# Two-layer cross-attention on eight cores: layer 0's scores from two 64-row tiles, softmax scaling in two pieces on two engines

**Profile.** How to read it: one execution, slowest core, us unless ns; L and a number is a source line. 1 busy time by engine, 2 the same in 40 slices (tenths; PEclk the granted TensorE clock), 3 DMA queues, 4 the chain that set the end, 5 groups by cost and what they waited for, 6 DMA issues and landing times.

```text
span 154.2 us, 2736 instructions; the slowest of 8 cores (152.6 to 154.2 us)
## 1 busy us (share of the span) xinstructions
PE 116.3 (75%) x942; PEld 98.3 (64%) x942; DVE 104.1 (68%) x241; ACT 94.1 (61%) x374; POOL 54.8 (36%) x52
## 2 busy tenths in 40 slices
PE   0198999689979899997978996767596497287034
PEld 0037998389967799796967974745495396274011
DVE  0437902199996559659886556949989769962683
ACT  3409969999465776982764126499978947500030
POOL 8721232000899205998022204993000004100500
PEclk9999999969999999999999999999999659855555
DMA  4999999700000000000000000000000000000004
GB/s 114 209 232 245 268 351 213 247 16 0 4 2 0 0 0 4 2 0 0 4 0 0 4 0 0 0 0 2 2 4 0 0 0 4 0 0 0 0 0 136
DMA packets 7628, 7.96 MB, mean 52 GB/s; under 512 B 704, under 2 KB 6976, under 8 KB 7616
## 3 DMA queue, kind: packets, MB, share of 16 engines
q1 hardware_dynamic: 7472, 7.70, 18.2%
q10 hardware_dynamic: 144, 0.10, 0.4%
HBM read 7.28 MB, written 0.52 MB: 51 GB/s over the span
## 4 chain that ended last, share of the span: by engine, by line
DVE 30%; ACT 25%; PE 22%; issue 8%; DMA 7%; SPq 5%; POOL 1%; DVEq 0%; ACTq 0%
ACT pr L776 16%; DMA raw_c<-in_wv 7%; PE bank L403 4%; ACT kbd L712 4%; SPq L366 4%; PE bank L518 3%; DVE lowest L963 3%; PE bank L405 3%; PE bank L404 3%; DVE pT L981 3%; DVE q1s L1009 2%; DVE pr L976 2%; DVE mant L913 2%; DVE attT_lo L1020 2%; DVE xn L953 2%
## 5 line engine op out<-in xcount | busy, mean ns | idle before, releaser
L776 ACT ACTIVATE pr<-bank,lowest 128x77 f32<-128x77 f32 x128 | 39.7, 363 | 8.3 <-DVE lowest L963 8.3
L776 ACT ACTIVATION_READ_ACCUMULATOR pr<-bank,lowest 128x1 f32 x128 | 30.8, 244 | 0.0
L518 PE MATMUL bank<-columns_s,pr 128*77 128x128 f32 x128 | 19.3, 302 | 4.7 <-DVE pr L976 4.3
L1149 POOL TENSOR_TENSOR ve<-mv,eps_s 128x2 f32<-128x2 f32 x8 | 1.9, 241 | 56.1 <-DVE mv L946 56.1
L518 PEld LDWEIGHTS bank<-columns_s,pr 128*77 128x77 f32 x128 | 16.8, 167 | 6.7 <-DVE pr L976 5.3
L963 DVE TENSOR_REDUCE lowest<-bank 128x4 f32<-128x308 f32 x32 | 13.5, 469 | 6.1 <-PE bank L492 5.9
L403 PE MATMUL bank<-Wo_lo,attT_hi 128*128 128x256 f32 x40 | 13.1, 328 | 4.6 <-DVE attT_lo L1020 3.1
L976 DVE TENSOR_TENSOR pr<-pr,inverse 128x616 f32<-128x616 f32 x16 | 15.3, 958 | 0.6
L802 ACT ACTIVATE attT_hi<-bank 128x512 fp32r<-128x512 f32 (+1 forms) x12 | 6.4, 535 | 14.0 <-PE bank L569 4.2
L492 PE MATMUL bank<-kbd,q0s 128*128 128x156 f32 x64 | 10.8, 313 | 3.9 <-ACT q0s L750 2.0
L787 ACT ACTIVATE pT<-bank 77x512 f32<-77x512 f32 x16 | 9.6, 602 | 6.1 <-PE bank L518 6.1
(11 more groups left out here) (134 smaller groups left out, 321.6 us busy)
## 6 DMA issues: line engine op xcount, KB each, us to landing
raw_a<-in_wq SPq DMA_DIRECT2D x5, 256.0 KB, 6.4
raw_b<-in_wk SPq DMA_DIRECT2D x4, 256.0 KB, 8.6
raw_c<-in_wv SPq DMA_DIRECT2D x2, 512.0 KB, 11.3
raw_d<-in_wo SPq DMA_DIRECT2D x1, 1024.0 KB, 14.3
x<-in_x SPq DMA_DIRECT2D x2, 256.0 KB, 6.1
out_x<-x SPq DMA_DIRECT2D x4, 128.0 KB, 2.0
rows_s<-in_rows SPq DMA_DIRECT2D x1, 384.5 KB, 10.4
trig_s<-in_trig SPq DMA_DIRECT2D x1, 260.0 KB, 14.3
```

Source lines behind the costliest of these rows:

```text
L518: last = nc.tensor.transpose(o[0:KEYS, cols(j)], pr[n % PR][:, 4 * c + j, :], idf[:])
L776: last = nc.scalar.activation(pr[n % PR][:, h, :], o[:, (h % 4) * KP:(h % 4) * KP + KEYS], ACT.Exp, bias=lowest[layer][b][:, t, at_h], acc ...
```

**Timings so far.**

| what | before |
|---|---|
| time, median of 3 runs | 157.3 us (156.97 to 158.09) |
| profiled execution | 156.46 us, span 154.2 us on its slowest core (152.6 to 154.2) |
| granted TensorE clock of that core, mean | 0.901 |
| busy PE, DVE, ACT, POOL | 116.3, 104.1, 94.1, 54.8 us |
| chain that ended last | DVE 30%, ACT 25%, PE 22%, issue 8%, DMA 7%, SPq 5%, POOL 1% |

**Computes.**

```python
def attention(x, ctx, Wq, bq, Wk, bk, Wv, bv, Wo, bo, H, D):   # layer 0: H 16, D 64; layer 1: H 16, D 16
    q = (x @ Wq.T + bq).reshape(n, 256, H, D)
    k = (ctx @ Wk.T + bk).reshape(n, 77, H, D)
    v = (ctx @ Wv.T + bv).reshape(n, 77, H, D)
    weights = softmax(einsum('nqhd,nkhd->nqkh', q, k) / sqrt(D), axis=2)
    out = einsum('nqkh,nkhd->nqhd', weights, v)
    return out.reshape(n, 256, H * D) @ Wo.T + bo

# x: (16, 256, 256), ctx: (16, 77, 256)
x = x + attention(layernorm(x), ctx, ..., 16, 64)                  # layer 0
x = x + real(ifft(fft(layernorm(x)) @ w_freq)) + bias
x = x + attention(layernorm(x), ctx, ..., 16, 16)                  # layer 1
x = x + fp8_linear(layernorm(x))
```

**Change tried.** Layer 0's keys are kept as they come, two heads above each other in 64 rows each, and each head's scores are a 64-row matmul; even heads go to one bank and odd heads to the other, alternating. The eviction of a key tile is one instruction on 128 rows where there were two on 64. The reciprocal becomes a step of its own (`inv`), and the multiplication two pieces of four heads: the even pieces on VectorE, the odd on GpSimd. TensorE waits for each piece by itself. The steps keep their order; the copies of the transposed probabilities are renamed (`copy`), with the same engines.

```diff
 def rows0(b, u):
     t, half = u // 2, u % 2
-    for c in range(2):
-        wait_taken(pe, "q0", b, 2 * half + c)
-        o, full = open_bank("rows0", b, (u, c))
-        for j in range(2):
-            m = 4 * half + 2 * c + j
-            wait_taken(pe, "keys0", 0, m)
-            last = nc.tensor.matmul(o[:, cols(j, 2 * KP)], q0s[b][:, m, cols(t)],
-                                    kbd0[:, b, m, :], start=True, stop=True)
-        last.then_inc(full, 1)
+    for m in range(4 * half, 4 * half + 4):
+        wait_taken(pe, "q0", b, m // 2)
+        wait_taken(pe, "keys0", 0, m)
+    sides = [open_bank("rows0", b, (u, c)) for c in range(2)]
+    for j in range(4):
+        for c, (o, full) in enumerate(sides):
+            last = nc.tensor.matmul(o[:, cols(j, KP)], q0s[b][HALF[c], 4 * half + j, cols(t)],
+                                    k0s[HALF[c], b, 4 * half + j, :], start=True, stop=True)
+            if j == 3:
+                last.then_inc(full, 1)

 def turn(layer, b, u):
     n = place("pr", str(layer), b, u)
-    if new(pe, pr_ready, n + 1):
-        pe.wait_ge(pr_ready, n + 1)
     for c in range(2):
+        if new(pe, pr_ready[n % PR][c], n // PR + 1):
+            pe.wait_ge(pr_ready[n % PR][c], n // PR + 1)
         o, full = open_bank(f"turn{layer}", b, (u, c))
...
 def keys0():                                            # ScalarE
     for m in range(PAIRS):
         o, taken = wait_filled(act, "keys0", 0, m)
-        for h, rows in enumerate(HALF):
-            last = nc.scalar.activation(
-                kbd0[rows, :, m, cols(h, KP)], o[rows, 0:CTX].rearrange("p (l k) -> p l k", k=KP),
-                ACT.Identity, bias=bk0_scaled[rows, m:m + 1], scale=float(D0) ** -0.5)
-        last.then_inc(taken, 1)
+        nc.scalar.activation(k0s[:, :, m, :], o[:, 0:CTX].rearrange("p (l k) -> p l k", k=KP), ACT.Identity,
+                             bias=bk0_scaled[:, m:m + 1], scale=float(D0) ** -0.5).then_inc(taken, 1)
...
-def normalise(layer, b, u):                             # VectorE
-    n = place("pr", str(layer), b, u)
+def invert_sums(layer, b, u):                           # VectorE, step inv
     heads = cols(u % 2, UH)
     for c in range(2):
         wait_taken(dve, f"rows{layer}", b, (u, c))
     nc.vector.reciprocal(inverse[layer][b][:, u // 2, heads], sums_s[layer][b][:, u // 2, heads]).then_inc(inverse_ready, 1)
-    if new(dve, inverse_ready, n + 1):
-        dve.wait_ge(inverse_ready, n + 1)
-    nc.vector.tensor_tensor(pr[n % PR][:], pr[n % PR][:],
-                            inverse[layer][b][:, u // 2, heads].unsqueeze(2).to_broadcast([P, UH, KEYS]),
-                            ALU.mult).then_inc(pr_ready, 1)

+def normalise(engine, ops, layer, b, part):             # step p0, p1: part is 2u + c
+    u, c = part // 2, part % 2
+    n, heads = place("pr", str(layer), b, u), slice(UH * (u % 2) + 4 * c, UH * (u % 2) + 4 * c + 4)
+    if new(engine, inverse_ready, n + 1):
+        engine.wait_ge(inverse_ready, n + 1)
+    rows = pr[n % PR][:, 4 * c:4 * c + 4, :]
+    ops.tensor_tensor(rows, rows, inverse[layer][b][:, u // 2, heads].unsqueeze(2).to_broadcast([P, 4, KEYS]),
+                      ALU.mult).then_inc(pr_ready[n % PR][c], 1)

 POOL_ORDER = [
-    ("stats", 0, 0), ("stats", 1, 0), ("weight", 0, "wv0"), ("weight", 1, "wv0"), ("weight", 0, "wk1"),
-    ("weight", 0, "wv1"), ("bias", 0, 0), ("weight", 0, "wo0"), ("expand", 0, 0), ("weight", 0, "wq1"),
-    ("weight", 0, "wo1"), ("bias", 1, 0), ("stats", 0, 1), ("bias", 0, 1), ("stats", 0, 2), ("stats", 1, 1),
-    ("bias", 1, 1), ("expand", 1, 0), ("stats", 1, 2), ("stats", 0, 3), ("bias", 0, 3), ("stats", 1, 3),
+    ("square", 0, 0), ("stats", 0, 0), ("stats", 1, 0), ("weight", 0, "wv0"), ("p0", 0, 1), ("weight", 1, "wv0"),
+    ("p0", 0, 3), ("weight", 0, "wk1"), ("weight", 0, "wv1"), ("p0", 0, 5), ("bias", 0, 0), ("weight", 0, "wo0"),
+    ("p0", 0, 7), ("p0", 1, 1), ("p0", 1, 3), ("expand", 0, 0), ("weight", 0, "wq1"), ("weight", 0, "wo1"),
+    ("p0", 1, 5), ("bias", 1, 0), ("p0", 1, 7), ("stats", 0, 1), ("bias", 0, 1), ("stats", 0, 2), ("stats", 1, 1),
+    ("bias", 1, 1), ("expand", 1, 0), ("p1", 0, 7), ("p1", 0, 3), ("p1", 0, 1), ("stats", 1, 2), ("p1", 0, 5),
+    ("p1", 1, 1), ("p1", 1, 5), ("p1", 1, 3), ("stats", 0, 3), ("p1", 1, 7), ("bias", 0, 3), ("stats", 1, 3),
     ("bias", 1, 3),
 ]
 DVE_ORDER = [
...
-    ("turn0", 0, 3), ("rows0", 1, 1), ("rows0", 1, 2), ("p0", 1, 0), ("p0", 1, 1), ("parts0", 0, 2), ("p0", 1, 2),
...
+    ("rows0", 1, 2), ("inv0", 1, 0), ("p0", 1, 0), ("inv0", 1, 1), ("p0", 1, 2), ("parts0", 0, 2), ("inv0", 1, 2),
+    ("p0", 1, 4), ("copy0", 1, 2), ("parts0", 0, 3), ("add0", 0, 0), ("rows0", 1, 3), ("copy0", 1, 0), ("v1", 0, 0),
...
```

More of the change, by code:

```diff
@@ L85 @@
     ("stats", 1, 0), ("weight", 2, "wq0"), ("weight", 0, "wk0"), ("weight", 1, "wk0"), ("weight", 2, "wk0"),
[7 rows of a table removed]
-    ("turn_x", 0, 1), ("fourier", 0, 0), ("stats", 0, 2), ("parts0", 1, 0), ("parts0", 1, 3), ("norm", 0, 2),
[9 rows of a table removed]
[20 rows of a table added]
 ]
 POOL_ORDER = [
-    ("stats", 0, 0), ("stats", 1, 0), ("weight", 0, "wv0"), ("weight", 1, "wv0"), ("weight", 0, "wk1"),
-    ("weight", 0, "wv1"), ("bias", 0, 0), ("weight", 0, "wo0"), ("expand", 0, 0), ("weight", 0, "wq1"),
-    ("weight", 0, "wo1"), ("bias", 1, 0), ("stats", 0, 1), ("bias", 0, 1), ("stats", 0, 2), ("stats", 1, 1),
-    ("bias", 1, 1), ("expand", 1, 0), ("stats", 1, 2), ("stats", 0, 3), ("bias", 0, 3), ("stats", 1, 3),
+    ("square", 0, 0), ("stats", 0, 0), ("stats", 1, 0), ("weight", 0, "wv0"), ("p0", 0, 1), ("weight", 1, "wv0"),
[4 more added lines that the diff above has]
+    ("p1", 1, 1), ("p1", 1, 5), ("p1", 1, 3), ("stats", 0, 3), ("p1", 1, 7), ("bias", 0, 3), ("stats", 1, 3),
     ("bias", 1, 3),
@@ L227, in build @@
         q0s = each("q0s", [P, PAIRS, TOKENS])
-        kbd0 = sb("kbd0", [P, BATCHES, PAIRS, 2 * KP])
+        k0s = sb("k0s", [P, BATCHES, PAIRS, KP])
         v0s = sb("v0s", [KEYS, BATCHES, HD0])
@@ L298, in build @@
         att_hi, half_used = (sem(n) for n in ("att_hi", "half_used"))
-        lowest_ready, inverse_ready, pr_ready = (sem(n) for n in ("lowest_ready", "inverse_ready", "pr_ready"))
+        lowest_ready, inverse_ready = (sem(n) for n in ("lowest_ready", "inverse_ready"))
+        pr_ready = [sems(f"pr_ready{n}_", 2) for n in range(PR)]
         kbd1_step, kbd1_ready, kbd1_shifted = sem("kbd1_step"), sem("kbd1_ready"), sem("kbd1_shifted")
@@ L345, in earlier, with turned_copy @@
             return None if n < 0 else next(k for k, v in at_place[table].items() if v == n)
-        def pT_copy(engine, layer, b, u, c, copy):
+        def turned_copy(engine, copy, layer, b, part):
+            u, c = part // 2, part % 2
             n = place("pT", str(layer), b, (u, c))
@@ L358, in pT_copy, with add_query_bias @@
             copy(pT[n % PT][:].rearrange("p h t -> p (h t)"), o[0:KEYS, :]).then_inc(taken, 1)
+        def normalise(engine, ops, layer, b, part):
+            u, c = part // 2, part % 2
+            n, heads = place("pr", str(layer), b, u), slice(UH * (u % 2) + 4 * c, UH * (u % 2) + 4 * c + 4)
[4 more added lines that the diff above has]
+                              ALU.mult).then_inc(pr_ready[n % PR][c], 1)
+        def add_query_bias(engine, add, b, u):
+            if b == 1:
+                if new(engine, w8_step, DECODE_STEPS):
+                    engine.wait_ge(w8_step, DECODE_STEPS)
+                if new(engine, ctx_split, 1):
+                    engine.wait_ge(ctx_split, 1)
+            o, taken = wait_filled(engine, "q0", b, u)
+            for j in range(2):
+                m = 2 * u + j
+                last = add(q0s[b][:, m, :], o[:, cols(j, TOKENS)], bq0_s[:, m:m + 1])
+            last.then_inc(taken, 1)
         with nc.Block() as block:
@@ L556, in o0 @@
                             last = nc.tensor.matmul(o[cols(h, D0), cols(j)], v0s[:, b, cols(head, D0)],
-                                                    pT[place("pT", "0", b, (u, j // 2)) % PT][:, 2 * (j % 2) + h, :], start=True, stop=True)
+                                                    pT[place("pT", "0", b, (u, h)) % PT][:, j, :], start=True, stop=True)
                     last.then_inc(full, 1)
@@ L704, in keys0 @@
                 def keys0():
-                    if new(act, zeroed, 1):
-                        act.wait_ge(zeroed, 1)
                     if new(act, bias_scaled, 1):
@@ L739, in x_hi @@
                         nc.scalar.activation(xT[b][0][:, k, :], o[:, 0:TOKENS], ACT.Copy).then_inc(xT_hi, 1)
[L741 to L751, removed]
                 def queries1_hi(b):
@@ L784, in value_bias_copy, with copy, add_bias @@
                         nc.scalar.activation(bv_rows[:, 512 * n:512 * n + width], o[0:KEYS, 0:width], ACT.Copy).then_inc(taken, 1)
-                def turned_copy(layer, b, u):
```

(48 more changed lines are left out.)

**Effect.** Slower: a run takes 2.8% more time than it did.

The kernel got slower: 160.96 us median (160.13 to 161.56, 4 runs) against 157.13 us (155.51 to 158.09, 4 runs), a ratio of 1.0275 as estimated from the runs (of the medians 1.0244), 95% interval 1.0171 to 1.0379. The profiled execution took 161.44 us, with spans of 155.6 to 159.6 us on its cores (152.6 to 154.2 before).

The account below looks back on a forecast made before the run. No single engine was taken to limit the kernel, but a chain of waits passing between ScalarE, VectorE and TensorE. The terms, 2.9 + 0.8 - 2.5 - 0.7, gained 0.5 us: 156.8 us, range 154.0 to 160.0 us.

Parts of the forecast that it names:

- The multiplications: On VectorE: each multiplication halved to 0.48 us, sixteen halves freeing 7.6 us, 0.8 us of it counted on the path.
- the strongest way to slower: GpSimd and VectorE slow each other over products, fourth unit's piece holds TensorE 3 us longer: 160 us; chance of slower 0.30.
- The key evictions: On ScalarE: eight 128-row evictions take 3.2 us where sixteen 64-row ones took 6.46 us; 2.9 us counted as gained.
- GpSimd's queue: Layer 0's end: batch 1's third odd piece, behind expanded keys and weight remainders, ends at 79.0 us; TensorE loses 2.5 us.
- Layer 1: In layer 1 a norm waits behind an odd piece: 0.7 us lost.

**Why the prediction was wrong.**

Forecast was 156.8 us, between 154 and 160 us, and no change; measured was 160.96 us against 157.13 us. The main cause is GpSimd's half of the multiplications: with that alone the median core (of those with a mean granted clock over 0.83) took 157.65 us against 153.25 us for the kernel before, 4.4 us more; with the new scores alone it took 152.5 us, 0.75 us less. With both it was 2.95 us over the kernel before on one chip and 3.55 us on another.

**The multiplications, the step that failed.** The prediction priced VectorE's piece at half of the whole, 0.48 us, counted 7.6 us freed on VectorE and 0.8 us of it gained on the path. The piece takes 0.48 us when no GpSimd instruction is under way as it starts. That half of the mean of 958 ns is the time of a quiet piece is luck: before, a quiet multiplication took 0.80 us, and the mean held some of up to 1.79 us beside GpSimd's work, a sign of the collision that went unread. VectorE's multiplications fell by 3.5 us in all (15.3 to 11.8 us). GpSimd's list was now paced by the odd pieces, so its long weight remainder (4.56 us) slid from 44.95 to 50.91 us on core 1, under the fourth multiplication of batch 0, and VectorE's piece took 3.30 us. By then that core was 2.5 us ahead; after it, level. With the remainder cut in two and moved away, the piece took 0.48 us, and the median core was 1.0 us over the kernel before, not 2.95 to 3.55 us. The mutual slowing stood in the prediction only as the strongest way to slower, at 160 us, with the wrong place for it: the end of layer 0, with 3 us at TensorE behind an odd piece, where TensorE waited 1.0 us. That 160 us lies near the measured time is luck.

**The key evictions, gain mis-sized.** Counted were 2.9 us on the path. ScalarE's evictions fell from 6.46 to 2.43 us, more than half, but the exponentials then waited 2.63 us for scores and their maxima. From the copy ahead of the evictions to the first exponential, 7.45 us became 6.3 us in the median: 1.1 us. With the new scores alone, 0.75 us of it was left at the end. One multiplication, arriving earlier, met GpSimd's expansion of the keys (1.83 us instead of 0.81 us), but two reciprocals later VectorE was as far ahead as before; where the rest went is not shown.

**GpSimd's queue, right in kind, not in consequence.** Counted were 2.5 us at TensorE, for an odd piece behind the expansion of the keys that was to end at 79.0 us. It ended at 76.5 us on the same core, and on four of eight cores TensorE waited 0.8 to 0.9 us for it and 1.0 us for the next one. Taking these two pieces off GpSimd, with the remainder moved, did not help: they met the same expansion on VectorE, 3.16 us for 0.87 us of work, seven of eight cores then fell to the lower clock between 69 and 81 us, and the median core stood 2.05 us over the kernel before, where it had been 1.0 us over it with the pieces on GpSimd.

**Layer 1, undersized.** Counted were 0.7 us for a norm that waits behind an odd piece. Taking all of layer 1's odd pieces off GpSimd as well gave 1.5 us. In the profiled executions the median core took 77.2 us from VectorE's last reciprocal of layer 0 to the end before, 80.1 us after the change, and 77.3 us once these pieces were back on VectorE, so this term is of the size of the collision. Two costs were not seen: TensorE's wait of 2.1 us or more for the first odd piece, and VectorE's scaling and masking at the end, 0.79 and 1.37 us beside GpSimd's last piece and bias instead of 0.35 and 0.43 us.

**TensorE's clock, not foreseen.** Behind the collision TensorE ran out of work, and six of eight cores were granted the lower level for a while between 56 and 72 us; before, none was. The time is that of the slowest core, here 159.6 us where the median core of the execution took 155.9 us (154.2 and 152.85 us before). That the fall follows from the collision is borne out by the other kernels: of the profiled cores with a mean granted clock over 0.83, 13 of 16 fell to the lower level between 56 and 69 us with the long remainder in the way, and none of 20 with it moved. On the slowest core the fall cost some 2.7 us against a core that kept the full clock; the median core's 3 us do not need it, as two cores at full clock until 97 us took 155.8 and 156.8 us. How much of the measured time it makes up was not measured apart.

Still open is what the six early odd pieces cost by themselves: with only these on GpSimd and the remainder moved, the median core was 0.55 us over the kernel before, about what such a comparison leaves uncertain, and that includes the collision with the expansion.

**What to carry to other kernels.**

Half of an operation handed to GpSimd is not half the time on VectorE: before moving it, mark on both timelines every long GpSimd instruction and the VectorE instructions that work from SBUF (here multiplications, but also a scaling and a masking of one operand), and ask which will overlap once GpSimd's list waits for the new pieces. Short pieces behind late producers push all of an in-order engine's long background work later, into stretches where it had not been. A gain at the front of a chain also shifts what comes after into other neighbours, so price it at the next wait (here the row maxima), not by the instruction's own time.

**What the runs showed of the hardware.**

- A piece of 128x308 on VectorE takes 0.48 us alone and up to 3.31 us when a GpSimd instruction of 4.56 us is under way; two pieces in a row waited for two GpSimd instructions in a row (3.16 us). A masking that reads one SBUF operand was held up too: 1.37 us instead of 0.43 us.
- Sixteen TensorE instructions on 64 rows and 78 columns, two tiles in turn, took 1.12 us for a unit's scores, where eight on 128 rows and 156 columns took 1.22 to 1.33 us, all at full clock: the two tiles brought 0.1 to 0.2 us a unit.
